# Dense products issued in quarters between attention chunks, and half of the causal masks on GpSimd

## The diff under test

Dense units F1, QK, V and F2 are cut into four parts of two matmuls each, CP into two; the parts of a unit stand in the plan one by one, and the bank is accumulated over them. The filler takes them by cost (8 for a whole F1): up to 6 after a step's first scores, up to 4 between S and PV of a masked chunk or a group's first, and the rest of the chunk's share after PV. The share runs ahead by 1/0.98 in place of 1/0.94 where work of earlier tiles is in the mix, and the weaving of the two kinds of work loses its factor 0.9. The masks of tiles 0 and 1 of each batch are done by GpSimd, in its place in the plan, those of tiles 2 and 3 by VectorE as before.

```diff
+PARTS = {"F1": 4, "QK": 4, "V": 4, "F2": 4, "CP": 2}
+def _split(o):
+    out = []
+    for k in o:
+        n = PARTS.get(k[0], 1)
+        out += [("part", k, p, n) for p in range(n - 1)] + [k]
+    return out
+def _share(k):
+    u = k[1] if k[0] == "part" else k
+    return COST.get(u[0], 0) / PARTS.get(u[0], 1)
...
-        if a and (not c or 0.9 * da / ta <= dc / tc):
+        if a and (not c or da / ta <= dc / tc):
...
-    fill = _weave(_ahead(s + 1) if s + 1 < ns else [], behind)
+    fill = _split(_weave(_ahead(s + 1) if s + 1 < ns else [], behind))
...
     def take(upto, most):
         nonlocal done, i
-        units = 0
-        while i < len(fill) and units < most and done + COST.get(fill[i][0], 0) / 2 <= upto:
-            done += COST.get(fill[i][0], 0)
-            units += COST.get(fill[i][0], 0) > 0
+        first = done
+        while i < len(fill) and done - first < most and done + _share(fill[i]) / 2 <= upto:
+            done += _share(fill[i])
             o.append(fill[i])
             i += 1
-    take(1, 1)
+    take(6, 6)
     for c in range(4 * n):
-        past += wide[c] / 0.94
+        past += wide[c] / (0.98 if behind else 0.94)
         if c + 1 < 4 * n:
             o.append(("S", s, c + 1))
         if c % n >= 4 * t or c % n == 0:
-            take(total * past / span, 1)
+            take(total * past / span, 4)
         o.append(("PV", s, c))
         if c % n == n - 1:
             o.append(("end", s, c // n))
         if c + 1 < 4 * n:
-            take(total * past / span, 99)
+            take(total * past / span, 999)
...
+        def share(k, p, n):
+            return range(8 * p // n, 8 * (p + 1) // n), start_unit(k) if p == 0 else dense(k)
...
-        def f1(n, j, h):
-            bk = start_unit(("F1", n, j, h))
+        def f1(n, j, h, p=3, of=4):
+            ds, bk = share(("F1", n, j, h), p, of)
             K.wait_ge(pe, "pe", "xt_in", n)
-            for d in range(8):
+            for d in ds:
...
-            mm.then_inc(*K.up("pe_done", ("F1", n, j, h)))
+            if p == of - 1:
+                mm.then_inc(*K.up("pe_done", ("F1", n, j, h)))
...
             if c >= 4 * t:
-                K.wait_ge(pe, "pe", "dve_done", ("mask", n, i))
+                K.wait_ge(pe, "pe", masker(n)[1], ("mask", n, i))
...
+    def masker(n):
+        return ("pool", "pool_done") if n % NT < 2 else ("dve", "dve_done")
+    def mask(eng, n, i):
+        c = i % nchunk(n) - 4 * (n % NT)
+        who, done = masker(n)
+        if c >= 0:
+            e = chunk_no[n, i]
+            sq = PT4[:, e % 2, :, 128 * c:128 * c + 128]
+            K.wait_ge(eng, who, "act_done", ("exp", n, i))
+            eng.tensor_tensor(sq, sq, causal.unsqueeze(1).to_broadcast([128, 4, 128]), ALU.mult).then_inc(
+                *K.up(done, ("mask", n, i)))
```

More of the change, by code:

```diff
@@ L121 @@
 COST = {"F1": 8, "QK": 8, "V": 8, "F2": 8, "CP": 5, "R": 3, "T2": 4, "T3": 4, "NQ": 1, "NK": 1}
+PARTS = {"F1": 4, "QK": 4, "V": 4, "F2": 4, "CP": 2}
[8 more added lines that the diff above has]
+    return COST.get(u[0], 0) / PARTS.get(u[0], 1)
 def _cost(o):
-    return sum(COST.get(k[0], 0) for k in o)
+    return sum(_share(k) for k in o)
 def _weave(a, c):
-    ta, tc = max(_cost(a), 1), max(_cost(c), 1)
+    ta, tc = max(sum(COST.get(k[0], 0) for k in a), 1), max(sum(COST.get(k[0], 0) for k in c), 1)
     o, da, dc = [], 0, 0
@@ L486, in pool_prog @@
         for k in plan:
-            if k[0] in ("st1", "st2", "st3"):
+            if k[0] == "S" and k[2] > 0 and masker(k[1])[0] == "pool":
+                mask(pool, k[1], k[2] - 1)
+            elif k[0] == "PV" and k[2] == 4 * nchunk(k[1]) - 1 and masker(k[1])[0] == "pool":
+                mask(pool, *k[1:])
+            elif k[0] in ("st1", "st2", "st3"):
                 rstd(*k)
@@ L526, in turn, with qk @@
             mm.then_inc(*K.up("pe_done", (what, n, j)))
-        def qk(n, m):
-            bk = start_unit(("QK", n, m))
+        def qk(n, m, p=3, of=4):
+            ds, bk = share(("QK", n, m), p, of)
             for j in range(4):
@@ L534, in qk @@
                 K.wait_ge(pe, "pe", "dve_done", ("fold", 2 * m + 1))
-            for d in range(8):
+            for d in ds:
                 mm = pe.matmul(bank(bk), wqk_w[:, 1024 * d + 128 * m:1024 * d + 128 * m + 128],
                                lnT2_3[:, d, :], start=(d == 0), stop=(d == 7))
-            mm.then_inc(*K.up("pe_done", ("QK", n, m)))
+            if p == of - 1:
+                mm.then_inc(*K.up("pe_done", ("QK", n, m)))
         def rope(n, m):
@@ L559, in spread, with value @@
             pe.matmul(bank(bk, 128), ones, diag[:], start=True, stop=True).then_inc(*K.up("pe_done", ("MB", n)))
-        def value(n, j):
-            bk = start_unit(("V", n, j))
+        def value(n, j, p=3, of=4):
+            ds, bk = share(("V", n, j), p, of)
             K.wait_ge(pe, "pe", *emptied(("T2", n, j)))
@@ L566, in value, with project, f2 @@
                 K.wait_ge(pe, "pe", "dve_done", ("fold", 23))
-            for d in range(8):
+            for d in ds:
                 mm = pe.matmul(bank(bk), lnT2_3[:, d, 128 * j:128 * j + 128], wv_w[:, 512 * d:512 * d + 512],
                                start=(d == 0), stop=(d == 7))
-            mm.then_inc(*K.up("pe_done", ("V", n, j)))
-        def project(n, j, h):
-            bk = start_unit(("CP", n, j, h))
+            if p == of - 1:
+                mm.then_inc(*K.up("pe_done", ("V", n, j)))
+        def project(n, j, h, p=1, of=2):
+            gs, bk = ((0, 1) if p == 0 else (2, 3)), start_unit(("CP", n, j, h)) if p == 0 else dense(("CP", n, j, h))
             K.wait_ge(pe, "pe", "dve_done", ("y", n, 3))
-            pe.matmul(bank(bk), pick[0:64, :], c_eff[:, 512 * h:512 * h + 512], start=True, stop=False)
-            for g in range(4):
+            if p == 0:
+                pe.matmul(bank(bk), pick[0:64, :], c_eff[:, 512 * h:512 * h + 512], start=True, stop=False)
+            for g in gs:
                 mm = pe.matmul(bank(bk), y4[:, n % 3, g, 128 * j:128 * j + 128],
                                cp_w[:, 1024 * g + 512 * h:1024 * g + 512 * h + 512], start=False, stop=(g == 3))
-            mm.then_inc(*K.up("pe_done", ("CP", n, j, h)))
-        def f2(n, j, h):
-            bk = start_unit(("F2", n, j, h))
+            if p == of - 1:
+                mm.then_inc(*K.up("pe_done", ("CP", n, j, h)))
+        def f2(n, j, h, p=3, of=4):
+            ds, bk = share(("F2", n, j, h), p, of)
             K.wait_ge(pe, "pe", *emptied(("T3", n, j)))
-            for d in range(8):
+            for d in ds:
                 mm = pe.matmul(bank(bk), lnT3_4[:, j % 2, d, :],
@@ L587, in f2 @@
                                start=(d == 0), stop=(d == 7))
-            mm.then_inc(*K.up("pe_done", ("F2", n, j, h)))
+            if p == of - 1:
+                mm.then_inc(*K.up("pe_done", ("F2", n, j, h)))
         def scores(n, i):
@@ L622, in values @@
                 K.wait_ge(pe, "pe", "dve_done", ("yraw", b[0], b[1] // nchunk(b[0])))
+            if e == 0:
+                K.wait_ge(pe, "pe", "dve_done", ("y", -1, 3))
             first, last = c == 0, c == nchunk(n) - 1
@@ L675, in const_row @@
             mm.then_inc(*K.up("pe_done", "ceff"))
+        DENSE = {"F1": f1, "QK": qk, "V": value, "F2": f2, "CP": project}
         K.wait_ge(pe, "pe", "const_in", 0)
@@ L692, in pe_prog @@
                 values(*k[1:])
+            elif k[0] == "part":
+                DENSE[k[1][0]](*k[1][1:], k[2], k[3])
             elif k[0] == "F1":
@@ L857, in value_copy @@
             dve.tensor_copy(dst, bank(dense(k))).then_inc(*K.up("dve_done", ("ev",) + k))
[L859 to L866, removed]
         def y_copy(n, g):
@@ L962, in dve_prog @@
                 f2_add(*k[1:])
[L963 to L966, removed]
+            elif k[0] == "S" and k[2] > 0 and masker(k[1])[0] == "dve":
+                mask(dve, k[1], k[2] - 1)
+            elif k[0] == "PV" and k[2] == 4 * nchunk(k[1]) - 1 and masker(k[1])[0] == "dve":
+                mask(dve, *k[1:])
             elif k[0] == "end":
```

## The computation

```python
# x: (32, 2048, 1024) f32; 16 heads of 64, latent width 32
x = x + 0.5 * ffn(layernorm(x))     # ffn: x @ W.T + pooled(x) @ disha
x = x + attn(layernorm(x))
x = x + 0.5 * ffn(layernorm(x))

def attn(x):
    q, k, v = heads(x @ c_attn_w.T + b)
    q, k, v = (q @ q2l_w.T, k @ kv2l_w.T, v @ kv2l_w.T)   # to 32, biases too
    q, k = rotary(q), rotary(k)
    att = softmax(causal((q @ wqk_w.T) @ k.T * 32 ** -0.5))
    return ((att @ v) @ l2o_w.T) @ cproj_w.T
```

## Where the time went without the edit

| | |
|---|---|
| time, median of 3 | 2317.29 us (2314.52 to 2321.45) |
| profiled execution: time, span | 2322.75 us, 2321.2 us |
| TensorE busy (matmuls) | 1816.0 us, 78% |
| ScalarE busy | 1315.9 us, 57% |
| VectorE busy | 1170.6 us, 50% |
| GpSimd busy | 330.0 us, 14% |
| granted TensorE clock, mean of this core | 0.921 |
| last step of the second batch, bias of exp ready (1018.45 us) to that of the next step (1196.30 us) | 178 us, 64 chunks |
| starts of two full-width scores with one transpose unit between them | 1060.31 and 1062.93 us |
| weight loads idle ahead of scores that follow a dense product | 0.42 us (at 1066.52 us) |
| masks on VectorE | 256, 443 ns mean |
| chain that ended last | PE 57%, DVE 16%, ACT 16%, issue 9% |

### One profiled run, no edit

One profiled execution on the slowest core, in us unless ns is written; L12 is line 12 of the kernel. 1 busy time (PEld: TensorE's weight loads), 2 busy tenths in 40 slices (PEclk: granted clock), 3 DMA queues, 4 the chain that ended last, 5 costly groups with the idle time before them and its releaser, 6 DMA issues.

```text
span 2321.2 us, 36739 instructions; the slowest of 8 cores (2307.3 to 2321.2 us)
## 1 busy us (share of the span) xinstructions
PE 1816.0 (78%) x13578; PEld 640.3 (28%) x13578; DVE 1170.6 (50%) x2038; ACT 1315.9 (57%) x985; POOL 330.0 (14%) x582
## 2 busy tenths in 40 slices
PE   3577778888877787878877787878887788887776
PEld 1222222223222232323222232223322232222222
DVE  5455545445545645436445655545546544543323
ACT  1324565666754565666664465666674456576762
POOL 0111111111112111111111211111011211010000
PEclk9789989989999898989999899999998999998978
DMA  7574302115022221313113131312313031111111
GB/s 222 145 231 101 84 17 67 53 60 137 28 87 69 73 87 55 83 50 110 56 69 91 51 83 69 91 51 76 98 69 91 33 73 60 55 37 37 55 46 46
DMA packets 65026, 179.63 MB, mean 77 GB/s; under 512 B 5970, under 2 KB 26706, under 8 KB 64852
## 3 DMA queue, kind: packets, MB, share of 16 engines
q1 hardware_dynamic: 47956, 160.50, 20.8%
q0 software_dynamic: 16896, 16.78, 5.2%
HBM read 126.92 MB, written 67.11 MB: 84 GB/s over the span
## 4 chain that ended last, share of the span: by engine, by line
PE 57%; DVE 16%; ACT 16%; issue 9%; DMA 1%; DVEq 0%; SPq 0%; ACTq 0%; POOL 0%; POOLq 0%
ACT PT L988 14%; PE PS L536 10%; PE PS L585 9%; PE PS L514 9%; PE PS L601 7%; PE PS L625 5%; DVE bn L762 5%; PE PS L568 5%; PE PS L577 3%; PE PS L630 3%; DVE w_sb L818 2%; DVE PT L865 2%; DVE ln_sb L780 2%; PE PS L525 2%; PE PS L575 1%
## 5 line engine op out<-in xcount | busy, mean ns | idle before, releaser
L988 ACT ACTIVATE PT<-PS,bexp 128x2048 bf16<-128x2048 f32 (+3 forms) x640 | 1095.1, 1711 | 630.3 <-PE PS L601 629.1
L601 PE MATMUL PS<-q_sb,k_sb 32*128 32x512 bf16 (+3 forms) x2560 | 244.1, 369 | 188.8 <-ACT PT L988 188.1
L625 PE MATMUL PS<-PT,v_sb 128*32 128x512 bf16 (+3 forms) x2560 | 244.6, 371 | 160.0 <-DVE PT L865 152.9
L514 PE MATMUL PS<-me_w,xT_sb 128*128 128x512 bf16 x1024 | 288.7, 432 | 13.5 <-DVE me_w L939 7.4
L536 PE MATMUL PS<-lnT,wqk_w 128*128 128x512 bf16 x1024 | 256.7, 396 | 41.7 <-DVE w_sb L818 12.4
L585 PE MATMUL PS<-me_w,lnT 128*128 128x512 bf16 x1024 | 257.3, 397 | 6.0 <-DVE x_sb L805 3.2
L762 DVE BATCH_NORM_STATS2 bn<-x_sb 128x6 f32<-128x512 f32 x384 | 244.1, 678 | 2.8
L818 DVE SCALAR_TENSOR_TENSOR u_sb<-PS,bqk,cos_sb 128x512 bf16<-128x512 f32 x128 | 96.1, 751 | 295.1 <-PE PS L536 283.5
L630 PE MATMUL PS<-PT,consts_sb 128*32 128x512 bf16 (+3 forms) x2560 | 242.4, 365 | 0.0
L805 DVE SCALAR_TENSOR_TENSOR x_sb<-PS,x_sb 128x512 f32<-128x512 f32 x128 | 88.2, 689 | 222.1 <-PE PS L585 222.1
L460 POOL TENSOR_SCALAR vv<-mv 128x1 f32<-128x1 f32 x192 | 38.1, 199 | 1062.2 <-DVE mv L765 1062.1
(11 more groups left out here) (87 smaller groups left out, 1566.6 us busy)
## 6 DMA issues: line engine op xcount, KB each, us to landing
x_sb<-x SPq DMA_DIRECT2D x64, 512.0 KB, 6.1
x_d<-x_sb SPq DMA_DIRECT2D x64, 512.0 KB, 3.1
x_sb<-x_d SPq DMA_DIRECT2D x64, 512.0 KB, 3.8
out<-x_sb SPq DMA_DIRECT2D x64, 512.0 KB, 2.7
xT_sb<-xT POOLq DMA_DIRECT2D x32, 512.0 KB, 9.3
x_sb<-w_attn SPq DMA_DIRECT2D x24, 512.0 KB, 5.8
x_sb<-ffnT SPq DMA_DIRECT2D x8, 512.0 KB, 16.8
x_sb<-cprojT SPq DMA_DIRECT2D x8, 512.0 KB, 6.6
```

The costliest lines, as they stand in the source:

```text
L514: mm = pe.matmul(bank(bk), xT3[:, d, 128 * j:128 * j + 128], me_w[:, 1024 * d + 512 * h:1024 * d + 512 * h + 512], start=(d == 0), stop=(d ...
L601: mm = pe.matmul(PS[:, 512 * r + off:512 * r + 512], k_sb[32 * r:32 * r + 32, 2048 * kt + T * g + 128 * (c % 4): 2048 * kt + T * g + 128 * ...
L625: pe.matmul(PS[32 * r:32 * r + 32, 2048 + off:2560], v_sb[:, 2048 * kt + 512 * (c % 4) + 128 * g + 32 * r: 2048 * kt + 512 * (c % 4) + 128 ...
L988: act.activation(PT4[:, e % 2, :, off:], PS3[:, 0:4, off:], AF.Exp, bias=bexp[:, b:b + 1]).then_inc(*K.up("act_done", ("exp", n, i)))
```

## Expected

TensorE was taken to bound the steps with attention, waiting for exps and masks. Exp waits -70, masks -15, clock -25 and interruptions +50 summed to -60 us, about 2258 us, range 2205 to 2315.

## On the chip

Run time went up by 1.5%.

The changed kernel takes 2354.68 us (median of 4), the kernel before 2319.37 us beside it: a ratio of 1.0154, 95% interval 1.0127 to 1.0181. It is slower by 1.5%; the forecast was 2258 us.

The account below looks back on a forecast made before the run.

Parts of the forecast that it names:

- 15 us off the mask waits in all: TensorE's value products behind masks: 15 us off 152.9 us, with 128 of 256 masks on GpSimd, part of their slowness showing.
- 1.05 us for the mask: Masks moved to GpSimd: a product of this size was put at 1.05 us there, against 0.44 us on VectorE.
- 70 us of the exp waits go: TensorE's scores behind the exp of the chunk before: quarter units even out the filler, 70 us of 188.1 us go.
- The clock: TensorE's clock: shorter gaps keep it up; a twentieth of the span at full clock gives 20 to 30 us.
- the interruptions: TensorE's returns from dense products to scores or values: about 120 more, loads idle 0.42 us each, cost 50 us.
- the sum: The whole forecast: -70 exp waits, -15 masks, -25 clock, +50 interruptions, -60 us in all, about 2258 us.
- the forecast of the parts: The sum without the masks' 15 us: -70 exp waits, -25 clock, +50 interruptions.
- little gain in the last step of a batch: A batch's last step: 64 chunks take 178 us, 2.78 us each, so little to gain; more in the three before.
- The strongest way to a slower kernel: GpSimd's masks queue behind squares and norm factors, holding TensorE 0.8 us each (+100 us); interruptions eat the rest: 2345 us.
- 12% for slower: The chance given to a slower kernel, 0.12, against 0.82 for faster and 0.06 for the same.

Follow-up runs that it names:

- the parts alone: The changed kernel with all 256 masks back on VectorE, so only the cut units with the filler's new pace and weaving remain: 2259.12 us, ratio 0.9739 to the kernel before.

## Review

### Why the prediction was right on the parts and wrong on the masks

**The main cause.** The kernel is slower because the 128 masks of each batch's first two tiles, 16 a step, joined GpSimd's queue at a place where other work stands ahead of them that isn't ready, above all the norm factors, which wait for VectorE's statistics. TensorE waits for these masks before the value products: 159.7 us, of which, as counted in the timeline, 91 us (21 waits) with a norm factor just ahead of the mask, 24 us (8) with the bias of exp, 15 us (9) with squares, 9 us (4) with the issue of a DMA and 21 us (29) with nothing but masks. With the masks back on VectorE and the dense products in parts, the kernel took 2259.12 us, 2.6% under the kernel before, and all waits for masks were 89.0 us; with the masks on GpSimd it took 2354.68 us, and they were 176.3 us. With the same masks on GpSimd, of the same length, but issued at their own chunk's scores and so ahead of the factors and squares between two chunks, it took 2218.13 us and the waits for GpSimd's masks were 11.0 us.

**"15 us off the mask waits in all", the step that failed.** The prediction saw that a mask on GpSimd stays behind VectorE's statistics, and that part of the slower mask would show, and still priced the move as a small relief. In fact the parts alone took 64 us off the mask waits (152.9 to 89.0), and the move put 87 us on (to 176.3). The low waits behind VectorE's masks in the last two steps of each batch (16.6 us) are no merit of the move: with all masks on VectorE and the same parts they are about as low. What the step left out can be read in one wait that both kernels have. There the mask stands behind two rounds of statistics on VectorE before and after. But from the last aggregate to the value products it took 0.67 us with the mask on VectorE and 2.52 us with it on GpSimd, for two instructions of the factor stand between (0.19 and 0.55 us), and the mask takes 1.15 us where VectorE takes 0.40. With 0.86 us less dense work to cover it, the wait grew from 3.01 to 5.72 us. The prediction also took 1.05 us for the mask, from a square of the same size; on average it was 1.19 us.

The time of the move is 96 us with dense products in parts (ratios 1.0154 and 0.9739) and 60 us with whole units (1.0260). It costs more with parts; the likely reason is the smaller cover, at most half a unit (1.04 us) between scores and value products of a masked chunk, as in the wait above, but this was not tried by itself. On core 1 of the two kernels with parts the move costs 94 us: 91 us are longer waits for masks and 19 us longer busy time of TensorE, at a granted clock of 0.931 in place of 0.946, less 16 us of other waits.

**Duration or place.** Both count at the place that was chosen, and only the place had to change. Masks on GpSimd cut to one head, 457 ns each, left 117.3 us of waits and took 2297.83 us: 57 us back out of 96. Issued earlier, at their full 1199 ns, they gave back 139 us (ratio 0.9554). So the full-length mask was not too slow for the chunk; it started too late. The 139 us are more than the 96 that the move had cost; the likely reason is that on VectorE the mask stood behind statistics too, as in the wait above. The Trainium skill, "Perfetto Trace Analysis", section "Tensor Engine Instruction", calls the queues of ScalarE, VectorE and GpSimd strictly first in, first out; the trace agrees, with GpSimd idle for 6.16 us while a mask stood ready behind a factor that was not. The Trainium skill, "GPSIMD Engine Reference", section "Engine selection", puts a two-input elementwise operation at about twice VectorE's time; here it is 1188 ns on GpSimd against 443 ns on VectorE before, 2.7 times, and the measurement decides.

**The engine.** An early mask on VectorE, in its one queue with the evictions, took 2246 to 2249 us, only 10 us under the old place: TensorE's waits for masks went, and its other waits for VectorE grew. So for these masks GpSimd is the better engine, at the right place. There the move is good for some 40 us (2218 against 2259 us), and the place at which the change put it turned that into a loss of 96.

**"70 us of the exp waits go": right.** They went from 188.1 to 114.4 us (122.8 with the parts alone).

**The parts as a whole.** The clock was forecast to give 25 us and the interruptions (returns from a dense product to scores or values, 0.42 us of idle weight loads each) to cost 50. The parts alone saved 62 us. The exp and mask waits fell by 129 us with them (341.0 to 211.8), so about 67 us were given back. Most of that is a term that the sum doesn't have: TensorE's other waits for VectorE. Added up on core 1 of each kernel they grew from 105 to 176 us. TensorE's busy time there grew from 1806 to 1817 us, and in it lie both of the forecast terms. Their directions were right: the granted clock rose (0.926 to 0.946 on this core, 0.921 to 0.944 on the slowest), and the interruptions grew, from 572 to 770 as counted in the traces, 198 more and not about 120. At 0.42 us each that would be 83 us, an estimate; the two net to 11 us, where the forecast had 25, and the runs don't separate them. So the forecast of the parts, -45 us without its relief of the masks, came near the 62 measured in part by luck: 49 us more came off the mask waits than the whole change was given, and 71 us went onto waits that it did not name.

The prediction looked for little gain in the last step of a batch and for more in the three before. Over the four batches the parts saved 18 us in the 16-chunk steps and 32 us in the 48-chunk ones, lost 23 us in the 32-chunk ones, which hold more of the dense work now, and saved 39 us in the last ones. Of these 39, 28 us are the very last stretch, where the granted clock rose from 0.85 to 0.95, and to 0.96 with the parts alone. The parts, the new pace and the new weaving of the filler were not tried one by one.

**The other side.** The strongest way to a slower kernel was told as GpSimd's queue holding each of the 128 masks 0.8 us longer, 100 us in all, for 2345 us. Its size was nearly right: 96 us, or 0.75 us a mask. It named squares and norm factors; the factors had six times the share of the squares (91 and 15 us). 2345 us leaves the parts a gain of some 72 us, where 62 were measured: -62 and +96 make some +35 us, as measured. The path was right, and 12% for slower was too little.

### What to carry to other kernels

When an operation moves to an idle engine, read that engine's queue at the place where it will stand: what comes just ahead, and what that waits for. An engine with 14% busy time can still be 6 us late. Put work that the busiest engine waits for ahead of work that is only ready later, and look at what then stands behind it: on GpSimd nothing urgent did, on VectorE the evictions did, and there the early mask gained 10 us in place of 41. Try the changes of a bundle apart from each other: here one gave 2.6%, and the other took it and more.

### What the runs showed of the hardware

A mask, a two-input product of 128x512 bf16 whose second input is repeated over four heads, took 1183 to 1199 ns on GpSimd and 420 to 459 ns on VectorE, by the means of the runs; a square of 128x512 took 1038 to 1063 ns on GpSimd. The mask of one head, 128x128, took 457 ns on GpSimd, so by a line through the two sizes, an estimate, some 210 ns don't depend on the size ((1188 - 457) / 384 = 1.90 ns per column).

VectorE's application of the norm (128x1024) is longer while GpSimd works on a mask. It took 911 ns on average with the masks on GpSimd, 829 ns before:

```profile
L780 DVE TENSOR_SCALAR ln_sb<-x_sb,mv,rs 128x1024 bf16<-128x1024 f32 x128 | 106.0, 829 | 13.5 <-POOL rs L463 13.5
```

```profile
L831 DVE TENSOR_SCALAR ln_sb<-x_sb,mv,rs 128x1024 bf16<-128x1024 f32 x128 | 116.7, 911 | 9.4 <-POOL rs L481 9.4
```

In the timeline after, 15 of the 128 ran at the same time as a mask or square on GpSimd, and took 1.56 us on average; the other 113 took 0.82 us. The Trainium skill, "GPSIMD Engine Reference", section "Key points", says that the two engines share their SBUF interfaces, with contention for some of VectorE's instructions. The trace agrees; with 10.7 us over 128 operations it is too little to explain the result.
